# Turning a block's middle values between the high and the low second products of the block before

## The diff under test

The second products are cut into two functions. In the loop's body the transposes of the block's middle values are issued after the 16 high products of the block in front and before its eight low ones, and they wait until the low part of the block in front has been made. A new semaphore counts the high products; ScalarE waits on it before it writes `hT_hi`, and VectorE waits for all second products before it writes `hT_lo`. ScalarE makes `hT_hi` ahead of the weighted result instead of behind it. The first three blocks and the last second products call both functions in a row, as before.

```
--- before.py
+++ after.py
@@ -414,6 +414,7 @@
         row_in = sem("row_in")
         ahead_in = sem("ahead_in")
         xT_done = sem("xT_done")
+        down_high_done = sem("down_high_done")
         xT_hi_ok = sem("xT_hi_ok")
         xT_ok = sem("xT_ok")
         silu_ok = sem("silu_ok")
@@ -660,7 +661,7 @@
             def hT_high(g):
                 act.wait_ge(hT_done, g + 1)
 
-                act.wait_ge(down_done, g + FREE)
+                act.wait_ge(down_high_done, g + FREE)
                 nc.scalar.activation(hT_hi[:, :, :], hT_ps[:, :, :], ACT.Copy).then_inc(hT_hi_ok, 1)
 
             def weigh_y(g):
@@ -682,8 +683,8 @@
                 nc.scalar.activation(r, r, ACT.Identity, scale=lane_stats[:, b, 1:2], bias=spread[:, 2, b:b + 1]).then_inc(normed, 1)
 
             def body(e, g, first):
+                hT_high(g - 1)
                 weigh_y(g - 2)
-                hT_high(g - 1)
                 silu_of(g)
                 xT_high(g + 1)
 
@@ -723,8 +724,8 @@
             xT_high(3)
             later_blocks(act, split_w13, body, after_first)
             g = last_block_of(act, table, E - 1)
+            hT_high(g)
             weigh_y(g - 1)
-            hT_high(g)
             weigh_y(g)
 
         @block.vector
@@ -836,6 +837,7 @@
 
             def hT_low(g):
                 dve.wait_ge(hT_hi_ok, g + 1)
+                dve.wait_ge(down_done, g + FREE)
                 nc.vector.tensor_tensor(hT_lo[:, :, :], hT_ps[:, :, :], hT_hi[:, :, :].bitcast(f32),
                                         ALU.subtract).then_inc(hT_ok, 1)
 
@@ -1037,6 +1039,7 @@
         def _(pe):
             whole = lasting.whole[:, :]
             pe.sem_inc(down_done, FREE)
+            pe.sem_inc(down_high_done, FREE)
             pe.wait_ge(pool_step, 2)
 
             def keep_clock(n):
@@ -1131,7 +1134,7 @@
                     last = nc.tensor.transpose(xT_ps[:, k * P:(k + 1) * P], row[:, k * P:(k + 1) * P], ident[:, :])
                 last.then_inc(xT_done, 1)
 
-            def down(g, w2_count, taken=False):
+            def down_high(g, w2_count, taken=False):
 
                 if not taken:
                     pe.wait_ge(y_ok, g + FREE)
@@ -1139,11 +1142,19 @@
                 pe.wait_ge(hT_hi_ok, g + 1)
                 for k in range(KF):
                     for b in (w2_hi, w2_lo):
-                        nc.tensor.matmul(y_ps[:, :], hT_hi[:, k, :], b[:, k, :], start=(k == 0 and b is w2_hi), stop=False)
+                        last = nc.tensor.matmul(y_ps[:, :], hT_hi[:, k, :], b[:, k, :], start=(k == 0 and b is w2_hi), stop=False)
+                last.then_inc(down_high_done, 1)
+
+            def down_low(g):
+
                 pe.wait_ge(hT_ok, g + 1)
                 for k in range(KF):
                     last = nc.tensor.matmul(y_ps[:, :], hT_lo[:, k, :], w2_hi[:, k, :], start=False, stop=(k == KF - 1))
                 last.then_inc(down_done, 1)
+
+            def down(g, w2_count, taken=False):
+                down_high(g, w2_count, taken)
+                down_low(g)
 
             def up_group(k, a, b):
                 for t, o in ((0, gate_ps), (1, up_ps)):
@@ -1178,8 +1189,10 @@
                     pe.wait_ge(w13_ok, KD * e + (k + 1))
                     up_chunk(k)
                 next_rows(g + 1)
-                down(g - 1, 2 * e if first else 2 * e + 2)
+                down_high(g - 1, 2 * e if first else 2 * e + 2)
+                pe.wait_ge(hT_ok, g)
                 turn_hidden(g)
+                down_low(g - 1)
 
             next_rows(0)
             pe.wait_ge(xT_hi_ok, 1)
```

## What the kernel has to compute

```
x = stm.reshape(b * t, d)                       # 2048 tokens of 512
logits = x @ gate_w.T
top_logit, top_idx = jax.lax.top_k(logits, 2)
gw = jax.nn.softmax(top_logit, axis=1)
for e in range(8):
    we = jnp.sum(jnp.where(top_idx == e, gw, 0), axis=1)
    gate = jax.nn.silu(x @ w1[e].T)             # 512 -> 1024
    up = x @ w3[e].T
    y = gate * up @ w2[e].T                     # 1024 -> 512
    out = out + we[:, None] * y
...
x = x + experts(groupnorm(x))
x = x + conv_1(groupnorm(x)); x = x + conv_2(groupnorm(x)); x = x + conv_3(groupnorm(x))
```

## Baseline

| what | value |
|---|---|
| median of 3 runs | 1006.56 us (1005.38 to 1010.02) |
| profiled execution, its own time | 1007.65 us |
| its span in the trace | 1006.0 us |
| TensorE matmul busy | 983.8 us (98%) |
| TensorE weight load busy | 827.4 us (82%) |
| VectorE busy | 496.7 us (49%) |
| ScalarE busy | 328.6 us (33%) |
| GpSimd busy | 259.6 us (26%) |
| granted TensorE clock, mean | 0.998 |

### Its profile

One profiled execution on the slowest core, in us unless ns is written; L12 is line 12 of the kernel. 1 busy time (PEld: TensorE's weight loads), 2 busy tenths in 40 slices (PEclk: granted clock), 3 DMA queues, 4 the chain that ended last, 5 costly groups with the idle time before them and its releaser, 6 DMA issues.

```text
span 1006.0 us, 14468 instructions
## 1 busy us (share of the span) xinstructions
PE 983.8 (98%) x5093; PEld 827.4 (82%) x5094; DVE 496.7 (49%) x664; ACT 328.6 (33%) x438; POOL 259.6 (26%) x360
## 2 busy tenths in 40 slices
PE   8999999999999999999999999999999999999998
PEld 6788888888888888888878888878888988798887
DVE  6892641461164263245155153167636994489311
ACT  6712531441153252244144153123411221122123
POOL 1102211221121111221111122123624355425431
PEclk9999999999999999999999999999999999999999
DMA  8675479539916958943985995252477466654758
GB/s 339 245 249 174 152 283 377 185 96 404 354 31 274 385 186 334 393 128 133 416 296 199 391 355 129 63 147 73 148 208 198 129 219 186 176 173 147 210 147 230
DMA packets 98212, 225.35 MB, mean 224 GB/s; under 512 B 9984, under 2 KB 64512, under 8 KB 84800
## 3 DMA queue, kind: packets, MB, share of 16 engines
q1 hardware_dynamic: 89952, 201.70, 55.9%
q0 software_dynamic: 8080, 23.07, 9.7%
q10 hardware_dynamic: 144, 0.11, 0.0%
HBM read 129.96 MB, written 99.09 MB: 228 GB/s over the span
## 4 chain that ended last, share of the span: by engine, by line
PE 69%; DMA 16%; SPq 6%; DVE 5%; issue 2%; ACT 2%; POOL 0%; DVEq 0%; ACTq 0%; POOLq 0%
PE gate_ps L1151 12%; PE up_ps L1151 12%; DMA w_raw<-in_w13T 11%; PE y_ps L1142 9%; PE head_ps L1779 6%; PE head_ps L1783 6%; PE head_ps L1780 6%; PE y_ps L1145 5%; SPq L503 3%; DMA ring<-filters 2%; PE hT_ps L1172 2%; DMA normal<-rows 1%; SPq L1360 1%; PE xT_ps L1131 1%; PE head_ps L1798 1%
## 5 line engine op out<-in xcount | busy, mean ns | idle before, releaser
L1151 PE MATMUL gate_ps<-front 128*128 128x512 f32 x560 | 176.3, 396 | 2.2 <-DVE front L984 0.9
L1151 PE MATMUL up_ps<-front 128*128 128x512 f32 x560 | 172.7, 390 | 0.0
L1779 PE MATMUL head_ps<-split,ring 128*128 128x256 f32 (+1 forms) x459 | 159.1, 347 | 6.4 <-DMA ring<-filters 4.4
L1783 PE MATMUL head_ps<-split,ring 128*128 128x256 f32 (+1 forms) x459 | 155.4, 338 | 1.2 <-DVE split L1573 1.2
L1780 PE MATMUL head_ps<-split,ring 128*128 128x256 f32 (+1 forms) x459 | 153.8, 335 | 0.0
L846 DVE TENSOR_TENSOR hidden<-silu,up_ps 128x1024 f32<-128x1024 f32 x35 | 42.7, 1221 | 211.1 <-ACT silu L677 211.1
L1151 PEld LDWEIGHTS up_ps<-front 128*128 128x128 f32 x560 | 105.1, 188 | 22.3
L573 POOL DMA_INDIRECT acc<-y_row,put x35 | 68.5, 1956 | 209.8 <-ACT y_row L670 208.9
L677 ACT ACTIVATE silu<-gate_ps 128x1024 f32<-128x1024 f32 x35 | 35.8, 1024 | 261.3 <-PE up_ps L1151 261.3
L1151 PEld LDWEIGHTS gate_ps<-front 128*128 128x128 f32 x560 | 102.1, 188 | 23.0 <-DVE front L984 2.3
L1142 PE MATMUL y_ps<-w_hi,hT_hi 128*128 128x512 f32 x280 | 112.2, 401 | 1.2 <-ACT hT_hi L664 1.2
(11 more groups left out here) (248 smaller groups left out, 1442.6 us busy)
## 6 DMA issues: line engine op xcount, KB each, us to landing
filters<-rows SPq DMA_DIRECT2D x48, 1568.0 KB, 18.9
w_raw<-in_w13T SPq DMA_DIRECT2D x32, 1024.0 KB, 6.2
ring<-filters SPq DMA_DIRECT2D x15, 1536.0 KB, 6.5
w_raw<-in_w2T SPq DMA_DIRECT2D x16, 1024.0 KB, 5.5
ring<-filters SPq DMA_DIRECT2D x144, 64.0 KB, 4.0
ring<-filters SPq DMA_DIRECT2D x12, 768.0 KB, 4.7
ring<-filters SPq DMA_DIRECT2D x15, 384.0 KB, 3.6
ring<-filters SPq DMA_DIRECT2D x9, 512.0 KB, 4.0
```

The source lines that it names most:

```text
L1151: last = nc.tensor.matmul(o[:, n, :], a[:, k, :], b[:, k, t, n * 512:(n + 1) * 512], start=(k == 0 and a is xT_hi and b is w13_hi), stop=( ...
L1779: nc.tensor.matmul(place, kernel_hi, x_hi, start=(u == 0 and a == 0), stop=False)
L1783: nc.tensor.matmul(place, kernel_hi, x_lo, start=False, stop=False)
```

## On the chip

Change in run time: +0.29%.

The changed kernel takes 1010.38 us (median of 14 runs, 1007.39 to 1012.01), the kernel before 1007.20 us in the same comparison (14 runs). The ratio is 1.0029, with a 95% interval of 1.0018 to 1.0039: 1.8 to 3.9 us slower. That is above the forecast range of 1003.5 to 1009.5 us, though within the 0.5% that had been given a chance of 0.88. The profiled execution of the changed kernel took 1012.01 us, 1.6 us over its median, so its trace shows somewhat more loss than the usual run.

A forecast was written before the change was run, and what follows sets the result against it. TensorE's own work was taken to set the time, busy 983.8 of 1006.0 us, with none removed. The sum was 1006.56 - 0.25, about 1006.3 us, with a range of 1003.5 to 1009.5.

The forecast's parts named there:

- TensorE's own work does not change: Expert blocks: same first products, four and eight transposes, high and low products, and changeovers; only the last two groups swap.
- The middle values are ready for the earlier transposes: Last block: transposes start 1.82 us earlier, at 653.88; middle values are finished at 652.26, leaving 1.62 us.
- The rival that forecast 1019 us: Seven blocks beginning an expert: weight splitting delays middle values, transposes wait up to 1.82 us each; slower by over 0.5%: 0.06.
- A gain of 0.2 to 0.3 us in the last block, once: Last block: low products cover the 1.21 us wait for the high part; products start near 657.7 instead of 657.93.
- What it adds are waits. The transposes now start earlier: Expert blocks: the change adds only waits; transposes start 1.82 us earlier, so middle values must be ready by then.
- the weighting in the last block: Last block: weighting the previous result comes last, after low products end near 656.6; it takes 0.69 us, products follow near 657.7.

## Review

### Why the prediction was wrong

The forecast was 1006.3 us, no change but for a quarter of a microsecond gained once; the kernel became 0.29% slower (ratio 1.0029, 1.0018 to 1.0039), 1010.38 us against 1007.20.

**The main cause.** A block's second products now end 0.79 us later against its start (17.68 us behind it instead of 16.89), because the eight transposes stand in front of their last eight. Two things wait for that end, and each passes the delay on to TensorE where no slack is left. (The loop is that over the expert blocks; the hand-over runs from its last block's first product to the last product of the first of the convolution's tasks.) One is the split of an expert's second weights, behind which the filter tables and the next expert's first weights stand on the transfer queue: the kernel before with that split alone delayed took 1.0012 times as long (1.0002 to 1.0021). The other is the weighting of the second-last result, behind which its addition and the reading back of the convolution's second batch stand: with the old order put back in the loop's last block alone, the ratio fell from 1.0029 to 1.0004 (0.9993 to 1.0014).

By the traces the late weights cost 1.1 us at three changes of expert and the late rows 1.2 us at the hand-over (TensorE's statistics product came 1.18 us later; in the changed kernel with 16 instead of 12 filler products in front of it, where TensorE's clock did not fall, the whole hand-over took 1.21 us more than before), 2.3 us of the 2.9 measured; the rest isn't accounted for. Other traces repeat both. At the three changes of expert 2.01 and 2.21 us were lost with the order and the release of before, and 3.11, 3.19 and 3.33 us with those of the change. The statistics product came 30.14 to 30.34 us behind the last block's first product in the five kernels whose last block had the old order, and 31.12 and 31.32 us in the two that had the new order and the 12 filler products of before.

**TensorE's own work does not change: right.** A block that waits for nothing took 17.68 us before and after. The eight low products took 1.91 us behind the transposes instead of 1.82, and the first products 10.89 us instead of 10.98, because the changeover from transposes to products moved from the one to the other.

**The middle values are ready for the earlier transposes: right.** In the last block they were done at 653.25 + 1.22 = 654.47 us, and the transposes began at 656.09, the 1.62 us of slack that had been forecast. The list of waits has one such wait of 0.3 us, as before. The rival that forecast 1019 us, transposes that wait for middle values at each change of expert, did not occur.

**A gain of 0.2 to 0.3 us in the last block, once: right by itself.** The last products began 18.71 us into the block's time instead of 19.13, a gain of 0.42 us (0.09 of it because the block's start is now counted behind the changeover). But that stretch was followed only to the products.

**"What it adds are waits. The transposes now start earlier": the step that failed.** The prediction asked only who must now be ready earlier, and not who is now served later. The low products' end releases the second-weight buffer and the second products' result, and neither release was priced; in the traces they cost 1.1 and 1.2 us. The one place where a later result was seen, the weighting in the last block, was followed to TensorE's next products and not on to the addition, the rows and the statistics. Behind those TensorE waited 1.45 us. The forecast leaned on TensorE's busy share of 98% (983.8 of 1006.0 us) and kept its range at 1003.5 to 1009.5 us; that share says nothing about waits that a change adds.

**What the runs leave open.** In the changed kernel's trace the granted clock fell to half of full speed, the lower of its two levels, behind the wait for the statistics, and the first task ended 2 us later than with more filler in that wait. The Trainium skill (TensorE: Matmul & The Clock Gate, section "What's actually happening") says that the slow state is the default and activity releases it. The trace agrees, with 0.59 granted from 677 to 682 us and 1.00 with the filler. Yet the kernel with the filler took 1.0026 times as long as before (1.0013 to 1.0040), against 1.0029, and the kernel before with less filler, whose clock fell too, 0.9995 (0.9983 to 1.0008). So in the kernel before these 2 us are not in the measured times; for the changed kernel the intervals are too wide to say. Where the 2 us are given back isn't shown either: in the trace with less filler the tasks behind the first took 317.52 us instead of 321.41, and TensorE waited 1.1 us instead of 4.4 for the transfers of the filters, but over eight traces these waits lie between 1.1 and 5.3 us and do not follow the hand-over.

Putting the old order back in the blocks that begin an expert made the kernel slower still (1.0071), and the third part of an expert's weights then came later; why it did, and whether that is the whole of this loss, is open as well. With the old order both there and in the loop's last block no loss could be measured (1.0010, 0.9995 to 1.0024), but the late third part still cost 1.42 us in that loop, so no run shows that the two releases are the whole loss.

The 1.10 us between the two traces before the loop is put down to the change by no run: kernels with the changed code reach that point at 88.20 to 89.81 us (88.20, 88.38, 88.78, 89.68, 89.81), and those with the code of before at 88.16, 88.19 and 88.58 us. In the changed kernel's trace the clock was at half there for some 3.4 us (from 22 to 26 us), and TensorE waited 1.09 us for GpSimd.

### What to carry to other kernels

When two groups of work on a full engine change places, list both sides: who must be ready earlier, and who waits for the group that now ends later, and follow the second list through buffers and transfer queues to the next time that the full engine needs something from it. A delay of under a microsecond per block cost nothing in blocks with slack and came through at the few places where the slack was already gone: the changes of expert, where waits of 0.4 to 1.0 us showed it, and the stage's end, where a chain of addition, reading back and statistics had run out just in time.

### What was not expected of the hardware

TensorE's granted clock fell behind single waits of 1.2 to 1.8 us at the hand-over, each time to half for 6.8 us, in all three traces that have such a wait there (1.22, 1.45 and 1.78 us), and in none of the five where the wait there was at most 0.2 us. But the length of the wait doesn't decide it. In the kernel before TensorE waited 1.21 us in front of the last products (657.93 us), with the old order at the changes of expert 1.65 us for weights (361.18 us), and in the changed kernel 1.66 and 1.60 us for filters (886.14 and 925.01 us), and in the 10 us behind each of these the granted clock stayed at 1.00. At the hand-over the wait stands among small products with gaps between them; in the trace of the kernel before a wait of 1.77 us for filters (919.09 us) was followed by a shorter fall, to half for some 3.4 us. What sets the difference isn't shown. The fall at the hand-over of the kernel before, brought about by cutting the filler, moved its first convolution task by 2 us and the kernel's time not at all (0.9995, 0.9983 to 1.0008).
